# First layer's left-over columns from step 58 on, accumulators cleared and the input maximum taken ahead of the ranks, and the rank sum by halvings

## The chip, the cores and the metric

The kernel runs on one core of one Trainium2 chip. The metric is the device time of the whole program in microseconds (us); less is better. The engines of the core are named as in the profile: PE (matmul, with PEld for its weight loads), DVE (vector), ACT (scalar), POOL (GpSimd) and SP, which here only issues DMAs. They run their own instruction streams and meet in semaphores.

## The reference

A graph network of 6250 nodes with 64 features and 206250 edges sorted by destination, four layers. What matters of it:

```
h = relu(layernorm(x))
for i in range(4):
    msg  = concat([h[src], h[dst]]) @ WM + bM
    mean = segment_sum(msg, dst) / deg;  mx, mn = segment_max / segment_min of msg
    var  = relu(segment_sum(msg*msg, dst)/deg - mean*mean);  std = sqrt(var)
    agg  = concat([mean, mx, mn, std, var, s])            # s: the segment sum
    hu   = (concat([h, agg, agg*amp, agg*att]) @ WU + bU) / sqrt(n)
    hm   = leaky_relu(batchnorm(hu) @ Wmix + bmix)
    h    = relu(batchnorm(hm + h)) + h
out = x + h
```

## The kernel before, in words

**Prologue.** For each of 6250 nodes (125 partitions x 50 tiles) the kernel finds where its edges begin, gathers windows of up to 64 sources (L908), and sorts them twice on DVE (L1195 to L1201). One edge of each node per block of 125 source nodes goes to the *dense* part. What is left over is a list of sources for each node. The nodes are then ranked by how many left-over sources they have: a one-hot `onehot` of the count (L1289), PE products with it, a running sum in `before` (L1295), an addition of the second products (L1314), a product with the one-hot (L1315), and a sum over the 68 bins (L1316) give `rank_i`. Then POOL scatters the 50 tiles of lists, `PAYB`, to `pos_d` by rank (L914), waits for them, loads them back in order as `lists` (L918), reads two loop bounds into registers and enters the loop over the layers.

**A layer.** PE makes the messages of all nodes, `T` (L1833). ACT copies them out, squares them and writes high parts into `split` (L625 to L700), and issues their store as `table` (L742). `split` needs two blank rows, which SP loads after the semaphore `t_ps` counts 1 (L513). The dense part then runs over 13 chunks of 482 columns; a chunk is 50 steps, taken in 13 quads of 4 steps. In a quad PE multiplies (L1887, L1899), ACT takes absolute values (L656) and DVE takes a running maximum and minimum (L1458, L1467). In the first layer alone DVE also makes the one-hot matrices `BK` (L1494) from numbers that SP loads (L473), and SP stores them (L498) for the later layers.

**The left-over columns.** Beside the dense part 457 columns in 166 groups of one to three are worked off in each layer. POOL gathers a column from `table` into a ring of 5 groups (L952). ACT multiplies it by its mask (L675), and DVE takes maximum and minimum (part 0: L1530, L1531) and, 6 steps later (`SUM_LAG`), adds the masked rows (part 1: L1535). Part 1 frees the slot: POOL waits on `joined` before it gathers the group five places on. In which step DVE and ACT come to a group is set by `group_at(g, span)`: the columns are spread evenly over the steps of a span, counted in steps over all chunks. `FIRST_SPAN` is the span of the first layer, `COL_SPAN` of the others. The accumulators of the later half of the tiles, `late`, are cleared by POOL (L935 to L937), the others by ACT (L736). At the quad in which the span of the first layer begins, DVE waits for `lists` and makes `masks` from it (L1572, L1575).

**The end of a layer's dense part.** After the last `joined` POOL stores the last share of accumulators to `left` (L944), waits, and gathers them by rank (L995); with the first of these the node part begins (L1670).

## Time and profile before

| what | value |
|---|---|
| device time, median of 3 runs | 3762.94 us (3759.68 to 3765.64) |
| the profiled execution, first to last instruction (span) | 3753.1 us |
| median less that span | 9.8 us |
| DVE busy over the span | 3027.9 us, 81% |
| PE busy over the span | 3045.5 us, 81% |
| POOL busy over the span | 2264.2 us, 60% |
| first gather of a column / node part of the first layer begins | 449.66 us / 1186.16 us |

The profile is one execution. The time of the profiled execution itself outside its span is not recorded; the median of the runs stands 9.8 us above the span. The shares are means over a prologue, four layers and an end, and tell little of one stretch: the rows further down are of stretches.

### The profile page before, as it was taken

How to read it: one execution, taken by the hardware profiler on the slowest of the kernel's cores; microseconds unless marked ns; L12 is line 12 of the kernel's file. 1: busy time of each engine (PE TensorE's matmuls, PEld its weight loads, DVE VectorE, ACT ScalarE, POOL GpSimd, SP SyncE). 2: the span in 40 equal slices, each digit the busy share in tenths (PEclk: the TensorE clock that was granted, in tenths of full speed). 3: DMA queues.
4: the chain of work that ended last, by engine and by line, in shares of the span. 5: the costliest groups of instructions: out<-in, count | busy, mean ns of one | idle time of the engine just before them, and what ended most of it. 6: DMA issues, size and time to landing. Idle time of an engine off the chain costs nothing.

```text
span 3753.1 us, 84273 instructions
## 1 busy us (share of the span) xinstructions
PE 3045.5 (81%) x26848; PEld 1805.3 (48%) x26848; DVE 3027.9 (81%) x5955; ACT 1821.6 (49%) x4172; POOL 2264.2 (60%) x2221
## 2 busy tenths in 40 slices
PE   0044798888787899999988799999978799999976
PEld 0022344444445755555547545555557455545564
DVE  6599788888887798888877788888877888888875
ACT  3301344444443665555545555555545655555544
POOL 6400757777775157777764177777761477777650
PEclk9997898989998999999999899999999999999987
DMA  7001887777787056666673266666670465666640
GB/s 220 18 0 30 268 272 251 258 255 257 259 287 276 20 177 187 193 187 198 207 247 100 70 189 193 186 189 198 214 240 21 138 196 188 189 199 202 235 151 35
DMA packets 237978, 675.71 MB, mean 180 GB/s; under 512 B 83871, under 2 KB 101003, under 8 KB 234827
## 3 DMA queue, kind: packets, MB, share of 16 engines
q1 hardware_dynamic: 126673, 426.42, 34.4%
q0 software_dynamic: 78400, 192.26, 17.6%
q10 hardware_dynamic: 32618, 54.15, 4.2%
q14 instruction: 222, 1.81, 0.1%
q8 instruction: 65, 1.06, 0.1%
HBM read 523.47 MB, written 153.60 MB: 180 GB/s over the span
## 4 chain that ended last, share of the span: by engine, by line
issue 28%; DVE 21%; POOL 19%; DMA 16%; PE 10%; ACT 5%; DVEq 1%; ACTq 1%; POOLq 0%; SPq 0%
POOL rows L952 16%; DMA rows<-table,lists 13%; PE bank L1985 3%; DVE scr L1458 3%; DVE accL L1535 3%; DVE scr L1467 2%; POOL accL L908 1%; DMA RE<-by_chunk 1%; PE bank L1899 1%; PE bank L1970 1%; DVE accL L1531 1%; DVE RE L1239 1%; ACT bank L656 1%; POOL accL L995 1%; DVE accL L1195 1%
## 5 line engine op out<-in xcount | busy, mean ns | idle before, releaser
L952 POOL DMA_INDIRECT rows<-table,lists x1828 | 1873.9, 1025 | 671.9 <-issue 514.5
L1899 PE MATMUL bank<-RE,split 125*64 125x482 bf16 x15600 | 1728.4, 371 | 27.4 <-ACT scr L632 25.3
L1899 PEld LDWEIGHTS bank<-RE,split 125*64 125x64 bf16 x15600 | 896.8, 111 | 761.8 <-issue 44.0
L1887 PE MATMUL bank<-RE,split 127*64 127x482 bf16 x7800 | 924.2, 373 | 206.1 <-DVE scr L1467 180.7
L656 ACT ACTIVATE bank<-bank 128x964 f32<-128x964 f32 x624 | 576.2, 923 | 647.7 <-DVE scr L1458 636.8
L675 ACT ACTIVATE split<-rows,masks 128x128 f32<-128x128 f32 x1828 | 597.0, 390 | 546.9 <-DMA rows<-table,lists 283.4
L1887 PEld LDWEIGHTS bank<-RE,split 127*64 127x64 bf16 x7800 | 433.8, 111 | 611.0 <-DVE scr L1467 248.1
L1458 DVE TENSOR_TENSOR scr<-scr,bank 128x964 f32<-128x964 f32 x624 | 691.8, 1109 | 36.5 <-ACT scr L651 16.7
L1467 DVE TENSOR_TENSOR scr<-scr,bank 128x964 f32<-128x964 f32 x624 | 691.2, 1108 | 5.6 <-ACT bank L656 3.0
L1530 DVE TENSOR_TENSOR accL<-accL,rows 128x192 f32<-128x192 f32 (+2 forms) x664 | 225.5, 340 | 341.3 <-DMA rows<-table,lists 329.8
L1535 DVE TENSOR_TENSOR accL<-accL,split 128x384 f32<-128x384 f32 (+2 forms) x664 | 343.6, 518 | 33.2 <-ACT split L675 31.7
L995 POOL DMA_INDIRECT accL<-left,nid x200 | 195.2, 976 | 86.3 <-issue 59.7
L1531 DVE TENSOR_TENSOR accL<-accL,rows 128x192 f32<-128x192 f32 (+2 forms) x664 | 221.9, 334 | 0.0
L914 POOL DMA_INDIRECT pos_d<-accL,nid x50 | 54.1, 1082 | 230.5 <-DVE nid L1320 215.5
L935 POOL MEMSET accL<- 128x3328 f32 x4 | 11.5, 2872 | 285.0 <-DVE tallest L1435 283.9
L1494 DVE TENSOR_SCALAR RE<-RE,col 128x2410 bf16<-128x2410 bf16 x130 | 120.7, 929 | 15.2 <-DMA RE<-by_chunk 14.9
L1985 PE MATMUL bank<-W,rows 128*125 128x192 f32 x624 | 122.3, 334 | 0.0
L1670 DVE TENSOR_TENSOR rows<-bank,accL 125x256 f32<-125x256 f32 x100 | 42.5, 425 | 95.4 <-PE bank L1958 57.2
L1985 PE MATMUL bank<-W,RE 128*125 128x192 f32 x576 | 110.6, 328 | 0.9 <-ACT RE L818 0.9
L651 ACT COPY scr<-bank 128x964 f32<-128x964 f32 x52 | 50.0, 961 | 107.3 <-DVE aggb L1476 91.2
L1985 PEld LDWEIGHTS bank<-W,rows 128*125 128x125 f32 x624 | 101.7, 192 | 0.2
L1985 PEld LDWEIGHTS bank<-W,RE 128*125 128x125 f32 x576 | 90.8, 187 | 1.3 <-issue 1.2
(292 smaller groups left out, 2650.2 us busy)
## 6 DMA issues: line engine op xcount, KB each, us to landing
RE<-ohd SPq DMA_DIRECT2D x395, 602.5 KB
RE<-by_chunk SPq DMA_DIRECT2D x130, 602.5 KB
ohd<-RE SPq DMA_DIRECT2D x130, 602.5 KB, 4.4
rows<-table,lists POOLq DMA_INDIRECT x1828
left<-accL POOLq DMA_DIRECT2D x20, 1280.0 KB
dense_d<-scr ACTq DMA_DIRECT2D x104, 241.0 KB
split<-dense_d ACTq DMA_DIRECT2D x16, 625.0 KB, 5.9
table<-accL SPq DMA_DIRECT2D x18, 448.0 KB
```

Of the source, the lines that this page charges most:

```text
L656: nc.scalar.activation(got, got, ACT.Abs).then_inc(S["g_abs"], 1)
L675: ins = nc.scalar.activation(masked_rows[:, g % GM_RING * GC + k, :], ring[:, b * GC + k, :], ACT.Copy, scale=masks[:, m:m + 1])
L952: nc.gpsimd.indirect_dma_start(ring[:, b * GC + k, :], None, table, bass.IndirectOffsetOnAxis(ap=lists[:, c:c + 1], axis=0)).then_inc(col_ ...
L995: nc.gpsimd.indirect_dma_start(Lv[:, a, j, :], None, left, bass.IndirectOffsetOnAxis(ap=rank_i[:, i:i + 1], axis=0)).then_inc(l_ld[j // 5] ...
L1458: nc.vector.tensor_tensor(top, top, got, ALU.max).then_inc(S["g_top"], 1)
L1467: nc.vector.tensor_tensor(low, low, got, ALU.min).then_inc(S["g_used"], 1)
L1530: nc.vector.tensor_tensor(acc[:, :, 2 * D:3 * D], acc[:, :, 2 * D:3 * D], got[:, :, 0:D], ALU.max)
L1531: nc.vector.tensor_tensor(acc[:, :, 3 * D:4 * D], acc[:, :, 3 * D:4 * D], got[:, :, 0:D], ALU.min).then_inc(S["tops"], 1)
L1535: nc.vector.tensor_tensor(acc[:, :, 0:2 * D], acc[:, :, 0:2 * D], masked_rows[:, g % GM_RING * GC:g % GM_RING * GC + w, :], ALU.add).then_ ...
L1887: ins = nc.tensor.matmul(pair_bank(i, k)[half(k), 0:CH], split[0:NP + 2, k, q, 0:D], columns_of(k, NP + 2), start=q == 0, stop=q == 2)
L1899: ins = nc.tensor.matmul(SB[h * D:(h + 1) * D, 0:CH], split[0:NP, k, q, h * D:(h + 1) * D], columns_of(k, NP), start=k == 0 and q == 0, st ...
L1985: ins = nc.tensor.matmul(u, aggT[j % 2][a][:, c * NP:(c + 1) * NP], W[:, W_U + c * 192:W_U + (c + 1) * 192], start=False, stop=a == 1 and ...
```

## The change

1. `FIRST_SPAN` goes from (80, 630) to (58, 632).
2. The three clears of `late` for the first layer move from after the load of `lists` to before the wait for the ranks; in the loop they stand under `If(l > 0)`. The two register loads of POOL move from behind the load of `lists` to ahead of the wait for the scatters, and the wait for `lists` out of the loop.
3. `PAYB` moves from the accumulator's memory to that of `lists` itself.
4. `fallers`, `heights` and the maximum of `hT` (L1327 to L1330) move from behind the ranks to ahead of the last window wait. The signal `t_ps` moves ahead of the running sums.
5. The small work on `tops_f` on one partition moves behind the ranks.
6. The sum over 68 bins is two additions of halves and a reduction of the last 17 bins.

```diff
-FIRST_SPAN = (80, 630)
+FIRST_SPAN = (58, 632)
...
-        PAYB = accL[:, 9600:9600 + TILES * PAY].bitcast(I32).rearrange("p (t f) -> p t f", f=PAY)
+        PAYB = lists[:, :].rearrange("p (t f) -> p t f", f=PAY)
...
+            late = acc3[:, HALF:TT, :]
+
+            def clear_late(at):
+
+                for k, (o, n, v) in enumerate(((0, 2 * D, 0.0), (2 * D, D, -HUGE), (3 * D, D, HUGE))):
+                    nc.gpsimd.memset(late[:, :, o:o + n], v).then_inc(S["cleared"], 1)
+                    wait(pool, "cleared", at + k + 1)
+
+            pool.wait_ge(S["hot_done"], 1)
+            clear_late(0)
             pool.wait_ge(S["rank_done"], 1)
             pool.wait_ge(S["paid"], 1)
             for i in range(TILES):
                 nc.gpsimd.indirect_dma_start(pos_d, bass.IndirectOffsetOnAxis(ap=rank_i[:, i:i + 1], axis=0),
                                              PAYB[:, i, :], None).then_inc(S["sc_pos"], 16)
-            pool.wait_ge(S["sc_pos"], 16 * TILES)
-
-            nc.gpsimd.dma_start(lists[:, :], pos_d.rearrange("(p t) f -> p (t f)", t=RT)).then_inc(S["pos_ld"], 16)
             pool.wait_ge(S["turns_done"], 1)
             more = pool.value_load(extra[0:1, 0:1], min_val=0, max_val=E // ROUND)
             rest = pool.value_load(turns[0:1, 0:1], min_val=0, max_val=REST)
+            pool.wait_ge(S["sc_pos"], 16 * TILES)
+
+            nc.gpsimd.dma_start(lists[:, :], pos_d.rearrange("(p t) f -> p (t f)", t=RT)).then_inc(S["pos_ld"], 16)
+            pool.wait_ge(S["pos_ld"], 16)
 
             with pool.Fori(0, LAYERS) as l:
 
-                cleared = [0]
...
-                wait(pool, "raise_v", l * RAISING + 2)
-                late = acc3[:, HALF:TT, :]
-                cleared_by(nc.gpsimd.memset(late[:, :, 0:2 * D], 0.0))
-                cleared_by(nc.gpsimd.memset(late[:, :, 2 * D:3 * D], -HUGE))
-                cleared_by(nc.gpsimd.memset(late[:, :, 3 * D:4 * D], HUGE))
-                pool.wait_ge(S["pos_ld"], 16)
+                with pool.If(l > 0):
+                    wait(pool, "raise_v", l * RAISING + 2)
+                    clear_late(l * 3)
                 wait(pool, "tab_st", (l + 1) * (16 * TABLE_STORES))
...
             for g in range(5):
+                if g == 4:
+                    dve.wait_ge(S["ld_wab"], 32)
+                    nc.vector.tensor_scalar(fallers[:, :, :], WAB[:, :, :], -MARGIN, 0.0, ALU.mult, ALU.max)
+                    step(nc.vector.memset(heights[:, :], 0.0))
+                    dve.wait_ge(S["h0_ev"], HALF)
+                    step(nc.vector.tensor_reduce(heights[:, 0:1], hT[:, :], AX.X, ALU.max))
                 dve.wait_ge(win_g[g], FOUND)
...
+            dve.wait_ge(S["paid"], 1)
+            nc.vector.nop().then_inc(S["t_ps"], 1)
...
             step(nc.vector.tensor_scalar(tops_f[0:1, :], upto, 1.0 / P, 0.5 - 0.5 / P, ALU.mult, ALU.add))
+            for k in range(SCAN_CHUNKS):
+                dve.wait_ge(S["ps2"], k + 1)
+                r = slice(k * SCAN, (k + 1) * SCAN)
+                step(nc.vector.tensor_tensor(before[:, r], before[:, r], bank[k][:, 0:SCAN], ALU.add))
+            step(nc.vector.tensor_tensor(before, before, onehot, ALU.mult))
+            for n in (BT // 2, BT // 4):
+                step(nc.vector.tensor_tensor(before[:, 0:n], before[:, 0:n], before[:, n:2 * n], ALU.add))
+            step(nc.vector.tensor_reduce(c2[:, 0:TILES], before[:, 0:BT // 4].rearrange("p (c i) -> p i c", i=TILES), AX.X, ALU.add))
...
-            step(nc.vector.tensor_reduce(c2[:, 0:TILES], before.rearrange("p (c i) -> p i c", i=TILES), AX.X, ALU.add))
...
-            dve.wait_ge(S["paid"], 1)
-            dve.wait_ge(S["ld_wab"], 32)
-            nc.vector.tensor_scalar(fallers[:, :, :], WAB[:, :, :], -MARGIN, 0.0, ALU.mult, ALU.max)
-            step(nc.vector.memset(heights[:, :], 0.0))
-            dve.wait_ge(S["h0_ev"], HALF)
-            step(nc.vector.tensor_reduce(heights[:, 0:1], hT[:, :], AX.X, ALU.max))
-            nc.vector.nop().then_inc(S["t_ps"], 1)
```

How the instructions stand, first on DVE around the ranks (`nid` holds the ranks; `scr` and `accL` hold the sums). Before:

```order
L1309 TENSOR_SCALAR round_number<-scr 1x64
L1310 CAST turns<-scr 1x1
L1314 TENSOR_TENSOR accL<-accL,bank 128x425 x8
L1315 TENSOR_TENSOR accL<-accL 128x3400
L1316 TENSOR_REDUCE scr<-accL 128x50
L1317 CAST nid<-scr 128x50
L1318 TENSOR_SCALAR scr<-nid 128x50
L1319 TENSOR_SCALAR scr<-nid 128x50
L1320 SCALAR_TENSOR_TENSOR nid<-scr 128x50
L1323 TENSOR_LOAD extra
```

The same place with the change:

```order
L1309 TENSOR_SCALAR scr<-accL 1x64
L1313 TENSOR_TENSOR accL<-accL,bank 128x425 x8
L1314 TENSOR_TENSOR accL<-accL 128x3400
L1316 TENSOR_TENSOR accL<-accL 128x1700
L1316 TENSOR_TENSOR accL<-accL 128x850
L1317 TENSOR_REDUCE scr<-accL 128x50
L1318 CAST nid<-scr 128x50
L1319 TENSOR_SCALAR scr<-nid 128x50
L1320 TENSOR_SCALAR scr<-nid 128x50
L1321 SCALAR_TENSOR_TENSOR nid<-scr 128x50
L1175 TENSOR_SCALAR scr<-scr 1x64
```

The small work on one partition now follows the ranks, and two additions stand ahead of the reduction.

Next on DVE, the place where the first layer's columns are opened (L1572 before is L1575 with the change; each is followed by the making of `masks` and then by part 0 of the first column). Before, in the eighth quad of the second chunk:

```order
L1458 TENSOR_TENSOR scr<-scr,bank 128x964
L1494 TENSOR_SCALAR RE<-RE,col 128x2410
L1467 TENSOR_TENSOR scr<-scr,bank 128x964
L1458 TENSOR_TENSOR scr<-scr,bank 128x964
L1494 TENSOR_SCALAR RE<-RE,col 128x2410
L1467 TENSOR_TENSOR scr<-scr,bank 128x964
L1572 CAST first_r<-lists 128x50
L1572 CAST DEGr<-lists 128x50
L1572 CAST CNT<-lists 128x50
```

With the change, in the third quad, before the two halves of the first chunk are merged:

```order
L1477 TENSOR_TENSOR aggb<-scr 128x482
L1479 TENSOR_TENSOR aggb<-scr 128x482
L1461 TENSOR_TENSOR scr<-scr,bank 128x964
L1497 TENSOR_SCALAR RE<-RE,col 128x2410
L1575 CAST first_r<-lists 128x50
L1575 CAST DEGr<-lists 128x50
L1575 CAST CNT<-lists 128x50
```

The opening moved forward by five quads of dense work.

Last on POOL between the window gathers and the layers' loop. Before:

```order
L914 DMA pos_d<-accL,nid 6400x68 x50
L918 DMA lists<-pos_d 128x3400
L920 TENSOR_LOAD extra
L920 ISA x2
L921 TENSOR_LOAD turns
L921 ISA x2
L923 UNCONDITIONAL_BRANCH
L923 ISA
L935 MEMSET accL 128x26x128
```

With the change:

```order
L916 MEMSET accL 128x26x128
L916 MEMSET accL 128x26x64 x2
L924 DMA pos_d<-lists,nid 6400x68 x50
L927 TENSOR_LOAD extra
L927 ISA x2
L928 TENSOR_LOAD turns
L928 ISA x2
L931 DMA lists<-pos_d 128x3400
L934 UNCONDITIONAL_BRANCH
L936 COMPARE_AND_BRANCH
```

The clears stand ahead of the scatters, the register loads ahead of the load of `lists`, and the loop body has one branch more.

## Rows read from the trace of the kernel before

**Rows 1.** Stretch, us; busy PE, PEld, DVE, ACT, POOL; clock; DMA share; GB/s.
```profile
491.80:1149.00 657.20, 545.41 (x4842) 281.36 (x4840) 542.41 (x891) 296.87 (x629) 499.52 (x448) 0.93 0.79 264
```

**Rows 2.** Waits, 440 to 1160 us: us in total, times, longest.
```profile
POOL rows L952 <- DVE accL L1535: 53.2, 34, 25.6
DVE accL L1530 <- DMA rows<-table,lists: 105.5, 64, 5.5
PE bank L1887 <- DVE scr L1467: 95.3, 46, 5.7
```

**Rows 3.** Timeline of POOL: start, us, line, xcount, idle before and its releaser.
```profile
365.22 0.99 POOL L914 DMA_INDIRECT pos_d<-accL,nid  x1 [215.53 <-DVE nid L1320]
438.36 0.58 POOL L918 DMA_DIRECT2D lists<-pos_d  x1 [4.08 <-DMA pos_d<-accL,nid]
440.01 2.87 POOL L935 MEMSET accL<- 128x3328 f32 x1 [1.07 <-issue]
445.10 1.48 POOL L937 MEMSET accL<- 128x1664 f32 x1 [0.15 <-POOL accL L936]
449.66 1.00 POOL L952 DMA_INDIRECT rows<-table,lists  x1 [3.08 <-issue]
453.53 1.42 POOL L952 DMA_INDIRECT rows<-table,lists  x1 [0.30 <-issue]
465.29 0.94 POOL L952 DMA_INDIRECT rows<-table,lists  x1 [0.30 <-issue]
491.81 0.94 POOL L952 DMA_INDIRECT rows<-table,lists  x1 [25.58 <-DVE accL L1535]
1147.52 0.94 POOL L952 DMA_INDIRECT rows<-table,lists  x1 [0.31 <-issue]
1163.73 0.58 POOL L944 DMA_DIRECT2D left<-accL  x1 [15.27 <-DVE accL L1535]
```

**Rows 4.** DMA issues, 300 to 500 us: KB each, median us from issue to landing.
```profile
lists<-pos_d POOLq DMA_DIRECT2D x1, 1700.0 KB, 10.2
```

**Rows 5.** Timeline of DVE.
```profile
151.25 3.79 DVE L1157 COPY_PREDICATED accL<-scr,accL 128x720 int32<-128x720 int32 x4 [9.82 <-DMA accL<-windows,scr]
324.53 1.82 DVE L1266 TENSOR_TENSOR accL<-accL 128x1600 f32<-128x1600 f32 x1
347.00 0.18 DVE L1169 TENSOR_SCALAR scr<-scr 1x64 f32<-1x64 f32 x1
348.88 5.00 DVE L1314 TENSOR_TENSOR accL<-accL,bank 128x425 f32<-128x425 f32 x8
357.65 6.49 DVE L1316 TENSOR_REDUCE scr<-accL 128x50 f32<-128x3400 f32 x1
366.35 0.43 DVE L1327 TENSOR_SCALAR fallers<-WAB 128x512 bf16<-128x512 f32 x1 [1.42 <-issue]
366.83 3.41 DVE L1330 TENSOR_REDUCE heights<-hT 128x1 f32<-128x3125 f32 x1
440.64 2.89 DVE L1494 TENSOR_SCALAR RE<-RE,col 128x2410 bf16<-128x2410 bf16 x1
480.36 0.20 DVE L1572 CAST first_r<-lists 128x50 f32<-128x50 int32 x1
490.74 0.28 DVE L1535 TENSOR_TENSOR accL<-accL,split 128x128 f32<-128x128 f32 x1
1186.16 0.42 DVE L1670 TENSOR_TENSOR rows<-bank,accL 125x256 f32<-125x256 f32 x1 [9.55 <-DMA accL<-left,nid]
```

**Rows 6.** Timeline of ACT.
```profile
141.97 0.26 ACT L601 COPY hT<-bank 128x125 f32<-128x125 f32 x1 [0.35 <-PE bank L1779]
376.06 0.62 ACT L690 CAST split<-accL 125x512 bf16<-125x512 f32 x1 [7.93 <-DMA split<-blank_row]
403.01 0.96 ACT L651 COPY scr<-bank 128x964 f32<-128x964 f32 x1 [14.23 <-issue]
```

**Rows 7.** The page's groups: xcount, busy, mean ns, idle before.
```profile
L935 POOL MEMSET accL<- 128x3328 f32 x4 | 11.5, 2872 | 285.0 <-DVE tallest L1435 283.9
```

More of the change, by code:

```diff
@@ L921, in _ @@
             rest = pool.value_load(turns[0:1, 0:1], min_val=0, max_val=REST)
+            pool.wait_ge(S["sc_pos"], 16 * TILES)
+            nc.gpsimd.dma_start(lists[:, :], pos_d.rearrange("(p t) f -> p (t f)", t=RT)).then_inc(S["pos_ld"], 16)
+            pool.wait_ge(S["pos_ld"], 16)
             with pool.Fori(0, LAYERS) as l:
-                cleared = [0]
-                def cleared_by(ins):
-                    cleared[0] += 1
-                    ins.then_inc(S["cleared"], 1)
-                    wait(pool, "cleared", l * 3 + cleared[0])
-                wait(pool, "raise_v", l * RAISING + 2)
-                late = acc3[:, HALF:TT, :]
-                cleared_by(nc.gpsimd.memset(late[:, :, 0:2 * D], 0.0))
-                cleared_by(nc.gpsimd.memset(late[:, :, 2 * D:3 * D], -HUGE))
-                cleared_by(nc.gpsimd.memset(late[:, :, 3 * D:4 * D], HUGE))
-                pool.wait_ge(S["pos_ld"], 16)
+                with pool.If(l > 0):
+                    wait(pool, "raise_v", l * RAISING + 2)
+                    clear_late(l * 3)
                 wait(pool, "tab_st", (l + 1) * (16 * TABLE_STORES))
@@ L1301, in _ @@
             step(nc.vector.tensor_scalar(tops_f[0:1, :], upto, 1.0 / P, 0.5 - 0.5 / P, ALU.mult, ALU.add))
+            for k in range(SCAN_CHUNKS):
[6 more added lines that the diff above has]
+            step(nc.vector.tensor_reduce(c2[:, 0:TILES], before[:, 0:BT // 4].rearrange("p (c i) -> p i c", i=TILES), AX.X, ALU.add))
+            step(nc.vector.tensor_copy(rank_i[:, :], c2[:, 0:TILES]))
+            nc.vector.tensor_scalar(start_i[:, :], rank_i[:, :], P.bit_length() - 1, None, ALU.arith_shift_right)
+            step(nc.vector.tensor_scalar(win_i[:, :], rank_i[:, :], P - 1, None, ALU.bitwise_and))
+            nc.vector.scalar_tensor_tensor(rank_i[:, :], win_i[:, :], float(RT), start_i[:, :], ALU.mult, ALU.add).then_inc(S["rank_done"], 1)
             rounded(tops_f[0:1, :])
@@ L1310, in _ @@
             nc.vector.tensor_copy(turns[0:1, :], upto_f[0:1, ROUND - 1:ROUND]).then_inc(S["turns_done"], 1)
-            for k in range(SCAN_CHUNKS):
-                dve.wait_ge(S["ps2"], k + 1)
-                r = slice(k * SCAN, (k + 1) * SCAN)
-                step(nc.vector.tensor_tensor(before[:, r], before[:, r], bank[k][:, 0:SCAN], ALU.add))
-            step(nc.vector.tensor_tensor(before, before, onehot, ALU.mult))
-            step(nc.vector.tensor_reduce(c2[:, 0:TILES], before.rearrange("p (c i) -> p i c", i=TILES), AX.X, ALU.add))
-            step(nc.vector.tensor_copy(rank_i[:, :], c2[:, 0:TILES]))
-            nc.vector.tensor_scalar(start_i[:, :], rank_i[:, :], P.bit_length() - 1, None, ALU.arith_shift_right)
-            step(nc.vector.tensor_scalar(win_i[:, :], rank_i[:, :], P - 1, None, ALU.bitwise_and))
-            nc.vector.scalar_tensor_tensor(rank_i[:, :], win_i[:, :], float(RT), start_i[:, :], ALU.mult, ALU.add).then_inc(S["rank_done"], 1)
             dve.wait_ge(S["turns_done"], 1)
```

## The prediction

> **What bounds the kernel now.** I read the waits of the first layer first, since every edit lies before it or in it. Two engines wait there. DVE waits 105.5 us, in 64 pieces, for gathered rows, and PE waits 95.3 us for DVE's minimum, which stands behind those waits in DVE's stream [rows 2]. So neither is the bound. POOL is: from 491.80 to 1149.00 it shows 499.52 us busy with 448 instructions, and between one gather and the next lies a fixed 0.3 us in which it issues. That makes 448 x (1.115 + 0.3) = 634 of 657 us [rows 1, 3]. A gather takes 0.94 us alone (and 1.12 us in the mean). POOL's own waits for DVE in this layer are 53.2 us, and one of them alone is 25.6 us [rows 2]. Next the timeline of POOL shows which: 13 gathers fill the ring of five groups between 449.66 and 466.2, and then POOL stands still until 491.81, because DVE opens the lists only at 480.36 and frees the first slot at 490.74 + 0.28 [rows 3, 5]. This stall lies inside the stretch that POOL bounds, so it is on the path.
>
> The end of the layer hangs on POOL too: last gather at 1147.52, last share stored at 1163.73, gathers by rank behind it, and the node part begins at 1186.16 on a wait for them [rows 3, 5].
>
> **The ranks.** Two edits shorten DVE's way to `rank_i`. The small work on one partition runs from 347.00 to 348.88 and goes behind the ranks: 1.9 us [rows 5]. The reduction takes 6.49 us for 3400 elements. In its place come an addition of 1700 elements, one of 850, and a reduction of 850. An addition of 1600 takes 1.82 us, so 1.95 and 1.0 us; a quarter of the reduction is 1.6 us; together 4.6 us, a gain of 1.9 us [rows 5]. The ranks come 3.8 us earlier, and with them POOL's first scatter, 365.22, and PE's messages [rows 3].
>
> **The chain of POOL up to the first gather.** Scatters, the wait of 4.08 us for their landing and the load of `lists` stay as they are. The load takes 10.2 us to land, from 438.36 to about 448.6 [rows 3, 4]. The clears, 440.01 to 446.58, and the two register loads ahead of them (in the gap of 1.07 us) lie inside that time, and POOL waits a further 3.08 us for the landing [rows 3]. So clearing early gives nothing here: the cost of the removed instructions was hidden behind the load. What is late next is the landing itself. The added branch at the top of the loop stands behind the landing now; I take 0.4 us, between nothing and the whole gap of 1.07 us that the entry and the register loads take today [rows 3]. First gather: 449.66 - 3.8 + 0.4 = 446.3. In later layers the clears wait anyway, 285.0 us over four layers for the maximum (L935), so the branch is hidden [rows 7].
>
> The early clears (some 6.6 us on POOL) now lie beside DVE's running sums. Today one one-hot compare beside the clears took 2.89 us (L1494 at 440.64), where its usual time is 0.9 us. The running sums and additions are another form, with one operand in PSUM, and no row shows them beside a clear. The bounds are 0 and the whole 6.6 us. I take 0: an operation with a PSUM operand is in the layer's loop beside the same clears without a wait on the path of DVE [rows 2, 5]. The Trainium skill (SBUF — State Buffer, "Who interferes with whom" and "SBUF: two separate sides") says that a VectorE operation in a two-port mode, such as a `tensor_scalar`, and a GpSimd operation lock each other out of a shared pair of ports. By it the compare's 2.89 us is explained and the sums are free, so it would leave my 0 as it is.
>
> **The maximum of the input and the blank rows.** `fallers`, `heights` and the maximum take 366.35 to 370.24, 3.9 us [rows 5]. Their new place is before the last window wait, where DVE idles 9.82 us [rows 5]; `hT` is complete at 142.23 [rows 6], so they end near 145.7, ahead of 151.25. Nothing is paid. Behind the ranks DVE is then ready for the first parts 3.8 + 3.9 = 7.7 us earlier by its own work. ACT waits 7.93 us there for the blank rows, which SP loads only after DVE's signal at 370.3 [rows 6]; with the signal ahead of the sums they land before the ranks are known, and ACT is limited by PE's messages. Its cast at 376.06 moves by 3.8 + 7.93 = 11.7 us; DVE, not free before, sets about 10 us. The dense part, with ACT's first copy at 403.01 [rows 6], begins some 10 us earlier. This is not on the path of POOL, yet it decides when the ring's first slot is freed.
>
> **The span.** The lists are opened in the third quad of the second chunk and not in the eighth, about 480.36 less 19 us of dense work, less the 10 us: near 451. They have landed at 448.6 - 3.8 = 444.8. Between opening and the first `joined` lay 10.7 us [rows 5], here the same order of work again: first slot free at about 462. POOL has gathered its 13 columns at 446.3 + 16.9 = 463.2. The stall of 25.6 us is gone but for the usual gap. At first DVE frees groups hardly faster than POOL fills them, and ACT loads weights in that chunk, so I put 3 us of new small waits there (bounds: 0, and the 27.6 us that all the other waits of the layer make, 53.2 - 25.6).
>
> **A cost against it.** In the stall POOL met no compare. The gather at 453.53 took 1.42 us and not 0.94 [rows 3]; over the layer the mean is 1.115 against 0.94, 78 us for some 115 compares, 0.7 us each [rows 1]. In the 25 us that POOL now fills there are five compares, less two that the dense part does before POOL starts; 3 x 0.7 = 2 us. The Trainium skill (SBUF — State Buffer, "SBUF: two separate sides") has such a rule: while VectorE is in a two-port mode GpSimd cannot write descriptors. By it each of these compares costs a gather up to its own 0.9 us, and the sum would be 3 us and not 2.
>
> **The sum.** From the second gather block on POOL's work is what it was, 491.81 to 1148.46 = 656.65 us. Its end becomes 463.2 + 3 + 2 + 656.65 = 1124.9, against 1148.46: 23.6 us earlier. The last group is due at step 632 and not 630, but it has the same six steps to its addition, and the tail (16 us to the store, 22 us to the node part) hangs on it as before. So the node part begins near 1162.6, and what follows does not change. The span becomes 3753.1 - 23.6 = 3729.5. The median stands 9.8 us above the span; I leave that as it is: **3739 us**. Bounds of the unknown terms: new waits 0 to 27.6, clears 0 to 6.6, branch 0 to 1.1, compares 0 to 5.
>
> **Rivals.**
>
> *Pace set by the steps, not by the gathers.* If the dense work itself took 1.2 us a step, POOL's early start would buy only room in a ring of five groups. Then the gain is the dense part's 10 us, less two steps (2.4 us) by which the last group is later: 3755. For it: with the new span there are 0.80 columns to a step against 0.83, so POOL needs 1.13 us a step and comes near to DVE. Against it: DVE's 105.5 us and PE's 95.3 us of idle time in 720 us; DVE has about 1.04 us of work to a step [rows 2]. 12%.
>
> *The clears hold up the running sums.* Then the ranks come 6.6 - 3.8 = 2.8 us later than today, and the stall is gone all the same: the gain is 23.6 - 6.6 = 17, 3746. That part of the change would then not do what it says. 8%.
>
> *Slower: the ring turns more slowly.* A slot is used again after a landing, ACT's mask, six steps and DVE's addition. Today the layer has 166 groups, some 31 turns of the ring behind the stall, 21.2 us each. If rows land later, because gathers, number loads and the stores of one-hots are closer together in the second chunk and after (DMA share 0.79 today [rows 1]), each turn is longer. From 0.8 us a turn the gain is gone; at 1.2 us a turn it is 13 us on the wrong side, 3776. Against it: a turn has only 53.2 - 25.6 = 27.6 us of waits in all, 0.9 us each, so the latency is mostly covered now, and the same bytes in 3% less time raise the share to 0.82. 4%.
>
> **How the numbers follow.** Forecast 76%, steps 12%, clears 8%, slower 4%. The measurement can tell about 0.2%, 7.5 us, from no change. Forecast and clears are faster; steps has its middle at 8 us, on the edge, so half of it is no change, and I add a little from the lower tail of the forecast: faster 0.87, same 0.09, slower 0.04. The range goes from the whole stall with no new cost and a few of the other waits gone (3730) up to the edge of the steps rival (3753).
>
> **What would show it right or wrong.** First scatter at about 361.4, first gather at 446 to 447, and no wait for `joined` above some 5 us behind the thirteenth gather. DVE's longest idle before the window copies still ends near 151. ACT no longer waits for the blank rows. The running sums keep their 1.10 us each. The last gather ends near 1125 and the node part begins near 1163; the gaps of the later layers are as before. Wrong it would be if DVE no longer waits for rows in the first layer (the steps rival), if the gathers' mean rises above 1.2 us, or if POOL's small waits grow beyond 50 us.

## The result and the profile after

The changed kernel takes 3731.13 us (median of 5 executions, 3725.99 to 3739.59). The comparison gives a ratio to the kernel before of 0.9937 [0.9923, 0.9952]: 0.63% or 23.7 us faster. The two medians themselves lie further apart, 3762.56 to 3731.13, and their quotient of 0.9916 falls outside that interval; of the five times of before three are those of the table above, and in four later comparisons its median was 3751 to 3756.5 us. So the ratio is the number to go by. The profiled execution of the changed kernel took 3731.13 us with a span of 3729.4: a time stands 1.7 us above its span, and not 9.8.

First POOL around the ranks and the lists, then at the thirteenth gather and at the end of the layer (timeline: start, us, line, xcount, idle before and its releaser). It answers to [rows 3]. Lines have moved: L924 is the scatter, L931 the load of `lists`, L1538 on DVE the addition that frees a slot.

```profile
336.14 5.96 POOL L916 MEMSET accL<- 128x3328 f32 x3 [187.04 <-DVE accL L1295]
361.95 1.00 POOL L924 DMA_INDIRECT pos_d<-lists,nid  x1 [19.86 <-issue]
...
437.89 0.58 POOL L931 DMA_DIRECT2D lists<-pos_d  x1 [6.54 <-DMA pos_d<-lists,nid]
449.73 0.99 POOL L952 DMA_INDIRECT rows<-table,lists  x1 [11.26 <-issue]
...
465.70 0.94 POOL L952 DMA_INDIRECT rows<-table,lists  x1 [0.30 <-DVE accL L1538]
...
1114.37 0.94 POOL L952 DMA_INDIRECT rows<-table,lists  x1 [0.30 <-issue]
1129.53 0.58 POOL L944 DMA_DIRECT2D left<-accL  x1 [14.22 <-DVE accL L1538]
```

The stall of 25.58 us at 491.81 is gone: the fourteenth gather, at 465.70, follows the one before it by the usual 0.30 us. The first gather has not moved at all (449.73 to 449.66), though the first scatter has, by 3.3 us. Most of what was won there went into the load's start: the wait for the scatters' landing is 6.54 us and was 4.08. The load takes 10.2 us to land in both kernels, and from the landing to the first gather there are now 1.7 us instead of 1.1.

DVE, at the places of [rows 5], and ACT, at those of [rows 6]:

```profile
141.75 3.41 DVE L1156 TENSOR_REDUCE heights<-hT 128x1 f32<-128x3125 f32 x1 [0.45 <-ACT hT L601]
150.69 3.80 DVE L1163 COPY_PREDICATED accL<-scr,accL 128x720 int32<-128x720 int32 x4 [5.53 <-DMA accL<-windows,scr]
...
337.91 1.10 DVE L1303 TENSOR_TENSOR_SCAN accL<-split,accL,bank 128x425 f32<-128x425 f32 x1 [0.16 <-DVE accL L1303]
355.67 3.01 DVE L1316 TENSOR_TENSOR accL<-accL 128x1700 f32<-128x1700 f32 x2
358.71 1.66 DVE L1317 TENSOR_REDUCE scr<-accL 128x50 f32<-128x850 f32 x1
...
448.08 0.21 DVE L1575 CAST first_r<-lists 128x50 f32<-128x50 int32 x1 [2.90 <-DMA lists<-pos_d]
461.01 0.29 DVE L1538 TENSOR_TENSOR accL<-accL,split 128x128 f32<-128x128 f32 x1
...
1150.99 0.43 DVE L1673 TENSOR_TENSOR rows<-bank,accL 125x256 f32<-125x256 f32 x1 [7.98 <-DMA accL<-left,nid]
```

```profile
364.39 0.62 ACT L690 CAST split<-accL 125x512 bf16<-125x512 f32 x1
387.76 0.96 ACT L651 COPY scr<-bank 128x964 f32<-128x964 f32 x1 [9.75 <-issue]
```

The maximum of `hT` lies wholly in DVE's idle time before the window copies, which still start near 151. The scans beside POOL's clears take 1.10 us each. ACT's cast comes at 364.39 without a wait for blank rows, and the dense part begins at 387.76, 15.3 us earlier. DVE opens the lists at 448.08 and even waits 2.90 us for them. The node part begins at 1150.99, 35.2 us earlier than in the trace before.

The waits of the first layer, 440 to 1160 us (in total, times, longest; compare [rows 2]), and the stretch that POOL bounds (columns as in [rows 1]):

```profile
DVE accL L1533 <- DMA rows<-table,lists: 86.3, 60, 6.3
PE bank L1890 <- DVE scr L1470: 74.0, 43, 6.4
POOL rows L952 <- DVE accL L1538: 15.6, 30, 2.6
```

```profile
465.70:1115.60 649.90, 549.87 (x5026) 284.92 (x5024) 557.10 (x904) 302.25 (x632) 504.28 (x449) 0.96 0.82 276
```

POOL waits 15.6 us for slots where it waited 53.2, with none above 2.6. DVE still waits 86.3 us for rows, so POOL is still the tighter of the two: 504.28 us busy and 449 gaps of 0.30 us make 639 of 649.90 us.

The table puts the traces of all runs side by side; the experiments speak of it. Times are us from the span's start, of one profiled execution each. The last column is from the node part of the first layer to the end of the span.

| kernel | ratio to before, 95% | first scatter / first gather | POOL's waits for slots (longest) | mean gather, ns | node part | rest |
|---|---|---|---|---|---|---|
| before | 1 | 365.2 / 449.7 | 53.2 (25.6) | 1115 | 1186.2 | 2566.9 |
| before_again | 1.0007 [0.9992, 1.0022] | 367.4 / 451.8 | 59.2 (22.6) | 1089 | 1180.7 | 2573.0 |
| after | 0.9937 [0.9923, 0.9952] | 362.0 / 449.7 | 15.6 (2.6) | 1125 | 1151.0 | 2578.4 |
| again | 0.9927 [0.9904, 0.9950] | 361.9 / 449.7 | 18.8 (2.0) | 1113 | 1143.8 | 2574.0 |
| span_only | 0.9941 [0.9920, 0.9961] | 364.7 / 447.4 | 22.5 (3.0) | 1110 | 1146.1 | 2570.8 |
| all_but_span | 0.9996 [0.9983, 1.0010] | 361.6 / 450.0 | 33.4 (13.0) | 1103 | 1161.0 | 2577.2 |
| late_dense | 0.9950 [0.9934, 0.9966] | 363.5 / 449.4 | 26.8 (4.4) | 1129 | 1158.1 | 2574.7 |
| clears_in_loop | 0.9915 [0.9898, 0.9931] | 362.5 / 450.5 | 16.4 (2.0) | 1127 | 1152.6 | 2582.0 |
| half_compare | 0.9878 [0.9850, 0.9906] | 367.5 / 454.2 | 20.1 (2.0) | 1057 | 1122.9 | 2577.3 |
| end_622 | 0.9915 [0.9899, 0.9932] | 362.5 / 449.3 | 13.0 (1.9) | 1107 | 1145.1 | 2574.1 |
| end_622_again | 0.9930 [0.9908, 0.9951] | 361.7 / 450.5 | 23.5 (2.9) | 1112 | 1153.5 | 2581.8 |
| one_port | 0.9933 [0.9913, 0.9954] | 361.8 / 444.1 | 72.9 (6.7) | 1015 | 1151.1 | 2580.3 |
| alternate | 0.9917 [0.9902, 0.9931] | 361.2 / 445.2 | 42.3 (4.1) | 1061 | 1148.5 | 2578.1 |
| split_lists | 0.9920 [0.9891, 0.9949] | 361.6 / 449.5 | 16.2 (1.9) | 1099 | 1140.3 | 2573.7 |

Two pairs of rows are the same kernel (before and before_again, after and again), as are end_622 and its repetition. They say how far one trace can be read: the node part differs by 5.5, 7.2 and 8.4 us between executions of one program. What is smaller than that is told by the ratios, or not at all.

### The profile page after: what moved, and what is told of

Same layout as the page of the kernel before. It is cut to its first block, busy times and chain, and to the rows that moved or that the text cites. A ratio compares the mean times of both kernels' runs of the same rounds, so it can differ in the third digit from the quotient of the medians.

```text
span 3729.4 us, 84280 instructions
## 1 busy us (share of the span) xinstructions
PE 3035.2 (81%) x26848; PEld 1789.6 (48%) x26848; DVE 3025.6 (81%) x5957; ACT 1823.6 (49%) x4172; POOL 2278.4 (61%) x2221
## 4 chain that ended last, share of the span: by engine, by line
issue 20%; POOL 13%; DVE 12%; PE 10%; DMA 10%; ACT 4%; DVEq 1%; ACTq 0%; POOLq 0%
POOL rows L952 12%; DMA rows<-table,lists 9%; PE bank L1988 4%; DVE scr L1461 2%; DVE accL L1538 2%; DVE scr L1470 2%; PE bank L1973 1%; PE bank L1902 1%; PE bank L1984 1%; ACT bank L656 1%; ACT scr L828 1%; DVE accL L1534 1%; POOL accL L995 1%; DVEq L411 1%; PE bank L1890 1%
## 5 line engine op out<-in xcount | busy, mean ns | idle before, releaser
L1461 DVE TENSOR_TENSOR scr<-scr,bank 128x964 f32<-128x964 f32 x624 | 693.9, 1112 | 24.9 <-ACT scr L651 12.2
L1470 DVE TENSOR_TENSOR scr<-scr,bank 128x964 f32<-128x964 f32 x624 | 693.6, 1112 | 6.5 <-ACT bank L656 3.6
L1538 DVE TENSOR_TENSOR accL<-accL,split 128x384 f32<-128x384 f32 (+2 forms) x664 | 346.1, 521 | 40.7 <-ACT split L675 39.5
L916 POOL MEMSET accL<- 128x1664 f32 (+1 forms) x12 | 23.6, 1963 | 471.9 <-DVE tallest L1438 283.8
L1497 DVE TENSOR_SCALAR RE<-RE,col 128x2410 bf16<-128x2410 bf16 x130 | 119.5, 920 | 17.4 <-DMA RE<-by_chunk 15.5
L806 ACT ACTIVATE accL<-rows 125x128 f32<-125x128 f32 x100 | 31.2, 312 | 119.7 <-DVE rows L1677 119.7
```

The costliest lines, as they stand in the source:

```text
L1461: nc.vector.tensor_tensor(top, top, got, ALU.max).then_inc(S["g_top"], 1)
L1470: nc.vector.tensor_tensor(low, low, got, ALU.min).then_inc(S["g_used"], 1)
L1538: nc.vector.tensor_tensor(acc[:, :, 0:2 * D], acc[:, :, 0:2 * D], masked_rows[:, g % GM_RING * GC:g % GM_RING * GC + w, :], ALU.add).then_ ...
```

## The experiments

### The span alone, and everything but the span

span_only is the kernel before with one line changed:

```diff
-FIRST_SPAN = (80, 630)
+FIRST_SPAN = (58, 632)
```

> The kernel before with the new span alone. In the kernel after, the first layer's node part began 35.2 us earlier than before (1150.99 against 1186.16), and POOL's waits for a freed slot fell from 53.2 to 15.6 us. If the span does nearly all of it, here: first gather at 449.7 as before, lists opened near 461, first slot freed near 472, so a stall of about 6 us behind the thirteenth gather in place of 25.6; the other waits about 15 us in place of 27.6; node part near 1155 to 1160, that is 26 to 31 us earlier; time 26 to 31 us below the kernel before. Rival: the small waits fell only because the dense part ran further ahead (15 us earlier start); then they stay near 27 us here and the gain is 17 to 19 us, node part near 1168.

all_but_span is the changed kernel with that line taken back.

> The kernel after with the old span (80, 630). If the early dense part matters only through the time at which the first slot is freed: lists opened near 465 (480.36 less 15), first slot freed near 476, a stall of about 9.5 us, the other waits near 27 us as before: node part near 1170, gain about 16 us. If the small waits fall with the early start of the dense part: node part near 1158, gain about 28 us. If the ranks and the early clears bought time by themselves, the first gather would be 2 to 3 us earlier than 449.7; I expect 449 to 450.

Measured: 0.9941 for the span alone, 0.9996 for all the rest. The two gains, 0.59% and 0.04%, make the change's 0.63%. The wait itself shows the same thing. First POOL of span_only, 440 to 1160 us, then POOL's gathers of all_but_span with more than a gap before them:

```profile
POOL rows L952 <- DVE accL L1535: 22.5, 41, 3.0
```

```profile
450.03 1.00 POOL L952 DMA_INDIRECT rows<-table,lists  x1 [11.57 <-issue]
...
480.39 0.94 POOL L952 DMA_INDIRECT rows<-table,lists  x1 [13.03 <-DVE accL L1538]
...
488.39 0.94 POOL L952 DMA_INDIRECT rows<-table,lists  x1 [3.02 <-DVE accL L1538]
```

With only the rest of the change the stall shrinks from 25.58 to 13.03 us, because the dense part starts earlier; with only the span it goes altogether, and with it the gain is complete. So the gain is the span's. Of span_only a gain of 26 to 31 us was expected, and the ratio gives 22. Its node part came at 1146.1, earlier than the 1155 to 1160 expected.

The expectation for all_but_span missed: 16 us at least were forecast from the halved stall, and the ratio gives 1.5, with an interval, [0.9983, 1.0010], that leaves room for 6. In its trace the node part is 19.7 us earlier than in before_again, which its median doesn't bear out: that execution, 3740.0 us, was the fastest of ten with a median of 3748.9. A part of the difference may be lost behind the first layer, where the traces with the new prologue are some 7 us longer (below); the rest is open.

### The dense part back in its old place, and the clears

late_dense puts `fallers`, `heights`, the maximum of `hT` and the signal `t_ps` of the changed kernel back behind the ranks.

> The kernel after with the maximum of the input and the signal for the blank rows put back behind the ranks. Theory (the dense part's own DMAs, started 15 us earlier, hold up the landing of the scatters, 6.54 us wait against 4.08): here the dense part starts only some 4 us earlier than before (ACT's first copy near 399), the scatters' wait is back near 4 us, the lists load is issued near 435 and the first gather comes at 446 to 447. The lists are opened near 457 and the first slot is freed near 468, so a stall of about 4 us; node part 1151 to 1156. Rival (the first gather is late for another reason, the added branch or the moved buffer): first gather stays at 449 to 450.

Its ACT and POOL (timeline; the first row of POOL is its last scatter):

```profile
375.94 0.62 ACT L690 CAST split<-accL 125x512 bf16<-125x512 f32 x1 [10.04 <-DMA split<-blank_row]
402.53 0.96 ACT L651 COPY scr<-bank 128x964 f32<-128x964 f32 x1 [13.86 <-issue]
```

```profile
432.04 1.15 POOL L924 DMA_INDIRECT pos_d<-lists,nid  x1 [0.30 <-issue]
436.74 0.58 POOL L931 DMA_DIRECT2D lists<-pos_d  x1 [3.56 <-DMA pos_d<-lists,nid]
449.41 1.00 POOL L952 DMA_INDIRECT rows<-table,lists  x1 [12.09 <-issue]
```

The wait for blank rows is back, 10.04 us, and the dense part begins at 402.53 as before. The 15 us of dense work that the edit brings are therefore real; in the time they are 0.9950 against 0.9937 and 0.9927, within the intervals.

The first gather comes at 449.4, where the rival had it and not the theory (446 to 447). The scatters do change with the dense part. With it late, the stretch from the first scatter to the load's issue is 73.25 us (73.1 in before, 72.8 in before_again, 71.3 in span_only); with it early it is 74.5 to 76.7 us in after, again, all_but_span, clears_in_loop, end_622, end_622_again and split_lists. The DMA share between 362 and 436 us is 0.68 in before and 0.78 in after. But the traffic alone does not set it. In half_compare, one_port and alternate (below) the dense part is early too, and the stretch is 73.9, 70.2 and 69.8 us: what differs in them is the compares beside the scatters. So the stretch goes with what DVE and the DMAs do beside it, and how much is whose was not separated. In late_dense the shorter stretch is offset by a first scatter 1.5 us later than in after and by a load that lands in 11.0 us instead of 10.2.

clears_in_loop puts the clears, POOL's two register loads and the wait for `lists` of the changed kernel back where they stood, and removes the branch:

```diff
-            pool.wait_ge(S["hot_done"], 1)
-            clear_late(0)
...
-                with pool.If(l > 0):
-                    wait(pool, "raise_v", l * RAISING + 2)
-                    clear_late(l * 3)
+                wait(pool, "raise_v", l * RAISING + 2)
+                clear_late(l * 3)
+                pool.wait_ge(S["pos_ld"], 16)
```

> The kernel after with the clears of the first layer, the two register loads and the wait for the lists put back where they were, and no branch. Theory (the clears lie under the 10.2 us of the lists load): first gather at 449 to 450 as in the kernel after, time the same as the kernel after within 0.2%; layers 1 to 3 as in the kernel before if the branch costs anything. Rival (the early clears bought time): first gather 3 us or more later, node part 3 us or more later.

```profile
437.61 0.58 POOL L926 DMA_DIRECT2D lists<-pos_d  x1 [5.42 <-DMA pos_d<-lists,nid]
439.83 2.87 POOL L916 MEMSET accL<- 128x3328 f32 x1 [1.64 <-issue]
...
444.92 1.48 POOL L916 MEMSET accL<- 128x1664 f32 x1 [0.15 <-POOL accL L916]
450.47 1.08 POOL L949 DMA_INDIRECT rows<-table,lists  x1 [4.06 <-issue]
```

The clears end at 446.4 and POOL waits 4.06 us more: they lie inside the load's landing, as forecast, and the ratio of 0.9915 shows no loss from putting them back. The landing of the load of `lists` itself, of clears_in_loop and then of the changed kernel:

```profile
DMA to landing us min/median/max: 11.8/11.8/11.8
```

```profile
DMA to landing us min/median/max: 10.2/10.2/10.2
```

So the load of clears_in_loop landed at 449.4 and that of the changed kernel at 448.1, and the first gathers follow 1.1 and 1.7 us later. It is so in every trace: 1.1 us in the four without the branch (before, before_again, span_only, clears_in_loop), 1.7 us in all ten with it. The branch, together with the entry into the loop that now stands behind the landing, costs 0.6 us, once.

The scans of clears_in_loop take 1.10 us without a clear beside them, as in the changed kernel with one: the running sums pay nothing.

```profile
339.00 1.10 DVE L1300 TENSOR_TENSOR_SCAN accL<-split,accL,bank 128x425 f32<-128x425 f32 x1 [0.16 <-DVE accL L1300]
```

### What a compare costs the gathers

half_compare compares only the first half of each 2410 numbers (the other half of `BK` is zeroed once, ahead of the scans, so a part of the one-hot matrices is left out):

```diff
-nc.vector.tensor_scalar(BK[b], VB[g % 2], answers, always,
+nc.vector.tensor_scalar(BK[b][:, 0:GB // 2], VB[g % 2][:, 0:GB // 2], answers, always,
```

> The kernel after with only the first half of each one-hot matrix compared (one operand of 1205 columns in place of 2410; the other half stays zero, so the one-hot matrices and what is computed with them are incomplete) and one memset more ahead of the dense part. It asks what the compares cost POOL. Theory: a compare holds up the gather beside it, so the mean gather of the first layer, 1.12 us against 1.00 in the later ones, falls to about 1.06, and as POOL bounds the layer its stream of 457 gathers gets some 25 us shorter (657 to 665 us now, 632 to 640 then), though DVE gains 45 us. Rival 1: the mean stays at 1.12 (the loads and stores of the one-hots make the gathers slow): stream unchanged. Rival 2: DVE bounds the layer: stream 45 us shorter.

Groups by line, 440 to 1165 us: xcount, busy and mean ns, idle before.

```profile
L952 POOL DMA_INDIRECT rows<-table,lists x457 | 483.0, 1057 | 159.9 <-issue 139.9 <-DVE accL L1539 20.1
L1498 DVE TENSOR_SCALAR RE<-RE,col 128x1205 bf16<-128x1205 bf16 x118 | 71.9, 609 | 18.5 <-DMA RE<-by_chunk 18.3
```

The same rows of the changed kernel:

```profile
L952 POOL DMA_INDIRECT rows<-table,lists x457 | 514.3, 1125 | 160.2 <-issue 144.6 <-DVE accL L1538 15.6
L1497 DVE TENSOR_SCALAR RE<-RE,col 128x2410 bf16<-128x2410 bf16 x117 | 107.5, 919 | 6.8 <-DMA RE<-by_chunk 6.6
```

DVE's waits for rows in half_compare:

```profile
DVE accL L1534 <- DMA rows<-table,lists: 76.6, 52, 4.6
```

The compare falls by 310 ns, the gathers by 31.3 us in all, and the stretch from the first gather to the last from 664.6 to 632.0 us. That is what a layer bound by POOL's own work would show, at the lower end of the 632 to 640 expected. It is no proof by itself, since DVE's compares also became 35.6 us shorter in all. What speaks for POOL is that DVE still waits 76.6 us for rows while POOL waits 20.1 us for slots, and the next run. The time follows, 0.9878 (from two executions) against 0.9915 to 0.9937.

one_port goes the other way. The compare reads its numbers as five rows of 482 at a pitch of 484 elements, which is the same work in another form (it is made on end_622, below). The numbers also land as five pieces:

```diff
-VB = [back[:, b * GB:(b + 1) * GB] for b in range(STREAM, STREAM + 2)]
+pitch = CH + 2
+VB = [... [[pitch, RING], [1, CH]] ... for k in range(2)]
```

> end_622 with the numbers that the compare reads laid out as five runs of 482 at a pitch of 484, and its result unbroken as before. Nothing else of the work changes. The Trainium skill (SBUF - State Buffer, Who interferes with whom; VectorE: DVE Perf Modes, What auto-detection actually checks) says that a tensor_scalar whose outermost dimension is odd on one side and even on the other does not use the shared ports. Theory: the compare then takes 1.3 to 1.5 us and not 0.91, no longer holds up the gathers, their mean in the first layer falls from 1.11 to about 1.00, and the stream of 457 gathers from 652 to 605 to 620 us; DVE has some 53 us more to do in the layer of the 86 us that it waits for rows, so it comes close to being the bound: gain 25 to 45 us on end_622. Rival 1 (the mean is not the compares' ports but their number loads): mean unchanged, no gain. Rival 2 (the number loads get slow, since they now land in pieces of 964 bytes): DVE's wait for the loads grows beyond 30 us from 7 and takes the gain. Rival 3 (DVE becomes the bound): stream 630 or more with POOL's waits for slots above 40 us.

```profile
L954 POOL DMA_INDIRECT rows<-table,lists x457 | 463.6, 1015 | 208.4 <-issue 135.5 <-DVE accL L1540 72.9
L1499 DVE TENSOR_SCALAR RE<-RE,col 128x2410 bf16<-128x2410 bf16 x119 | 180.9, 1520 | 18.3 <-DMA RE<-by_chunk 18.3
```

Its DVE waits for rows, in the same stretch:

```profile
DVE accL L1535 <- DMA rows<-table,lists: 10.5, 11, 1.6
```

The mean gather falls to 1015 ns, close to the 0.99 to 1.01 us of the later layers, which make no compares, and the compare takes 1520 ns. The Trainium skill (VectorE: DVE Perf Modes, "What auto-detection actually checks") lets such an operation use two ports only with outermost dimensions that are both even or equal; the five rows of the source are neither. The Trainium skill (SBUF — State Buffer, "SBUF: two separate sides") has GpSimd locked out of the shared pair, and unable to write descriptors, while VectorE runs in a two-port mode. Both agree with these two rows. DVE waits 18.3 us for the numbers, 7.8 in end_622, so their landing in pieces is not what matters. But POOL's saving of some 42 us turns into 72.9 us of waits for slots: DVE has hardly any waits for rows left (10.5 us), so it is DVE that bounds the layer now, and the time is the same as with the fast compare. This also settles the question left by half_compare. DVE's compares are some 70 us longer in all, yet the stretch from the first gather to the last is 661.9 us, where end_622 has 652.1 and end_622_again 662.1. So DVE had room before, and was not the bound. Here the load of `lists` is issued at 431.97 and the first gather comes at 444.05, some 5 us earlier than in end_622 (437.54 and 449.3) after nearly the same start of the scatters: the form of the compares beside the scatters reaches them too.

alternate has every second compare in the one form and the rest in the other, to find a point between the two bounds.

> end_622 with only every second compare in the form of one_port (1.52 us, beside which the gathers ran on) and the others as before (0.9 us, each costing POOL some 0.5 us). Theory (the layer is bound by the slower of two streams that differ by little): POOL saves half of 457 x (1.109 - 1.013) = 44 us, that is 22 us, and DVE takes half of 115 x 0.6 = 69 us, that is 35 us, out of the 86 us that it waited for rows. Mean gather 1.06, POOL's waits for slots 20 to 40 us, stream 635 to 645 us against 652 and 662 of end_622, node part 12 to 20 us earlier, time 3705 to 3718. Rival (DVE is already so near that any longer compare is paid at once): stream 650 or more, waits above 45 us, time as end_622.

Mean gather 1061 ns, waits for slots 42.3 us, ratio 0.9917 against 0.9915 and 0.9930 of end_622. The expected 12 to 20 us are not there, and the rival is nearer, with 656.9 us from the first gather to the last: what POOL saves, 21 us, comes back as waits. A mean compare of 1223 ns already takes the slack that DVE had.

### The end of the span

end_622 gives the changed kernel `FIRST_SPAN = (58, 622)`: the columns end ten steps sooner, so that the tail behind the last gather overlaps dense work.

> The kernel after with FIRST_SPAN = (58, 622), so 0.81 columns to a step and not 0.80, and 28 steps of dense work behind the last column instead of 18. If POOL bounds the layer and its small waits come from chunk borders: stream the same, 657 to 665 us, last addition 10 us or less after the last gather in place of 14, node part up to 4 us earlier, time 0 to 4 us less. If a denser span brings POOL's small waits back (15.5 us and 18.7 us now, 27.6 before): stream 5 to 10 us longer, time the same or 5 us more.

Run again in another set of runs:

> end_622 once more beside the two made from it, for the difference on the same chip: stream of the first layer 650 to 660 us, mean gather 1.10 to 1.12, time 0.991 to 0.993 of before.

0.9915 [0.9899, 0.9932] and 0.9930 [0.9908, 0.9951], with node parts at 1145.1 and 1153.5. Both intervals overlap that of the change. If the ten steps bring anything, it is too small to tell here.

### The load of the lists in two

split_lists (on end_622) loads the later half of `lists` first and lets POOL start on it:

```diff
+            nc.gpsimd.dma_start(lists[:, HALF * PAY:], by_row[:, HALF * PAY:]).then_inc(S["pos_hi"], 16)
+            nc.gpsimd.dma_start(lists[:, 0:HALF * PAY], by_row[:, 0:HALF * PAY]).then_inc(S["pos_ld"], 16)
+            pool.wait_ge(S["pos_hi"], 16)
...
```

> end_622 with the load of the lists in two parts, the later half of the tiles first, which is all that the first 14 groups need; POOL waits for the second part only before group 14. It moves the first gather alone. Theory: the first gather comes 3 to 5 us earlier (445 to 447), but DVE opens the lists no earlier than 447 to 449 and frees the first slot near 460, so POOL waits 1 to 3 us there and the node part comes 1 to 3 us earlier: not to be told from end_622 in the time. If the landing is slow because of what else is under way at that time and not because of its size, the first gather stays at 449.

```profile
438.31 0.58 POOL L932 DMA_DIRECT2D lists<-pos_d  x1 [6.49 <-DMA pos_d<-lists,nid]
438.88 0.58 POOL L933 DMA_DIRECT2D lists<-pos_d  x1
449.47 1.01 POOL L956 DMA_INDIRECT rows<-table,lists  x1 [10.01 <-issue]
```

The landings of the two halves, the first for which POOL waits, then the other:

```profile
lists<-pos_d POOLq DMA_DIRECT2D x1, 850.0 KB, 9.5
```

```profile
lists<-pos_d POOLq DMA_DIRECT2D x1, 850.0 KB, 12.9
```

Half the bytes land hardly sooner: 9.5 us for the first 850 KB, where the whole 1700 KB take 10.1 to 12.6 us in the other thirteen traces (10.2 in before [rows 4]). The load was issued 0.8 us later than in end_622, and the first gather stays at 449.5, as the second part of the expectation has it.

### The two kernels once more

> The kernel after once more, for the spread. In its trace layers 1 to 3 were 12 us longer together than in the trace of before (gather streams of 602.6, 607.8 and 608.7 us against 600.0, 604.2 and 602.3). If that is the spread from one execution to the next, the streams here lie anywhere between 600 and 609 us and the other three kernels of this call scatter likewise, with no relation to whether they have the added branch. If the added branch or the moved code costs it, again, all_but_span and late_dense show some 4 us more per layer than span_only.

> The kernel before once more, for its spread. The trace of before had the node part of the first layer at 1186.16 and gather streams of 600.0, 604.2 and 602.3 us in layers 1 to 3; four kernels with the added branch had 599 to 603, 607.6 to 608.1 and 606.0 to 608.7, one without it 598.9, 606.6 and 605.8. If the first trace was only a fast execution in the later layers, here layers 2 and 3 are near 606 each and the first layer's node part lies between 1175 and 1186. If the branch costs 2 us a layer, they are 604 or less again.

again gave 0.9927 [0.9904, 0.9950], before_again 1.0007 [0.9992, 1.0022]. They are the measure of spread in the table above. In before_again the stall is 22.64 us and all waits for slots 59.2 us: without the stall that is 36.6 us, where the trace on which the prediction rests had 27.6.

## Why the prediction was right, and where its steps were not

The direction, the size and the mechanism hold: POOL bounds the first layer (its waits beside DVE's, half_compare and one_port), the gain is the stall that the earlier span removes (span_only against all_but_span), and the small edits are worth next to nothing. The forecast of 3739 us is 8 us above the median, inside the range of 3730 to 3753. The gain was put at 23.6 us; the ratio gives 23.7. The span of the profiled execution was forecast at 3729.5 and is 3729.4. That closeness is luck: it is made of terms that missed and cancelled.

Held, by the prediction's own steps:
- The ranks: the halved sum takes 3.01 + 1.66 = 4.67 us, forecast 4.6; the first scatter comes at 361.95, forecast 361.4.
- The clears beside the scans cost nothing, and they had cost nothing behind the load (clears_in_loop).
- The maximum of the input is hidden before the window copies; ACT's cast comes at 364.39, forecast 376.06 - 11.7 = 364.4.
- First slot free at 461.30, forecast about 462. No wait for a slot above 2.6 us behind it.
- DVE still waits for rows, so the "steps" rival is out; it would have given 3755. (The 1.04 us of DVE work to a step that it was weighed with come out nearer 0.99: 542.41 us over some 550 steps [rows 1].) The "clears" rival fell with the 1.10 us scans, and the "ring" rival with waits of 15.6 us instead of more than 27.6.

Missed:
- *First gather, forecast 446.3, measured 449.73.* The step was: scatters, wait and load "stay as they are", so 3.8 us earlier ranks make a 3.4 us earlier gather. The scatters did not stay. From the first of them to the load's issue there are 75.9 us instead of 73.1, which is most of the miss. Another 0.5 us is the first scatter itself (361.95 for 361.4), and 0.2 us the branch and the loop entry, 0.6 where 0.4 was put. The load's landing is the same, 10.2 us. late_dense shows that the longer stretch goes with the early dense part, and one_port that the compares have a share in it. The same step erred in the dense part, put at 10 us earlier: it is 15.3. ACT's cast moved by the 11.7 us forecast, and from there to ACT's first copy there are 23.4 us instead of 27.0; DVE did not hold it back as assumed.
- *Small waits, forecast 27.6 + 3, measured 15.6.* I took the waits of one trace as a constant and added to them. Behind the fortieth gather POOL waits 22.4 us in before and 32.3 in before_again, but 12.2 in after, 17.4 in again, 15.0 in span_only and 16.3 in all_but_span. end_622_again, however, has 23.5 there and end_622 only 12.7, two executions of one program. So these waits move by some 10 us by themselves; that the change lowers them is likely, and which edit does it is open.
- *Compares, forecast + 2, measured + 4.8.* The price of 0.7 us each was the whole stretching of the gathers divided by the compares. But the later layers, with no compares, show means of 0.99 to 1.00 us against 0.94: some 25 us of the stretching belong to something else. What is left, 457 gathers at 1089 to 1125 less 997 ns, is 42 to 58 us, or 0.35 to 0.5 us for each compare; in half_compare it is 27 us, 0.23 us for each of its shorter ones. The + 4.8 can all be spread, which between executions of before alone is 1115 to 1089 ns, 12 us.
- *The layer's end, forecast 1162.6, measured 1150.99.* It is the sum: + 3.4 for the first gather, - 15.0 for waits, + 2.8 for compares, - 2.0 for the tail (36.6 us from last gather to node part, 38.6 before) and - 0.8 not placed.
- *"What follows does not change."* In this pair of traces 11.5 us come back after the first layer. Part is the trace of before, the shortest rest of all at 2566.9. Yet all eleven traces with the new prologue or most of it (2573.7 to 2582.0) lie above all three with the old (2566.9 to 2573.0), by 7 us in the mean, and but for split_lists they show 2 to 9 us more of stretched gathers in the three later layers than the mean of the old ones. No experiment was aimed at it; clears_in_loop only excludes the branch. It stays open whether a few us are lost there.
- *The median stands 9.8 us above the span.* It was no constant: every time on record stands 1.7 to 2.2 us above its own span, so the profiled execution of before must itself have been some 8 us below the median. With 2.1 in place of 9.8 the forecast would have been 3731.6; this is nearly the whole distance from 3739 to the median.

No variant that does the whole work beats the changed kernel by more than the intervals. end_622, split_lists and clears_in_loop (0.9915 to 0.9930) stand level with it.

## What to carry to other kernels

Look for the engine whose busy time and fixed gaps fill the stretch, then for the longest single wait inside that stretch: removing it with the span alone gave 22 us for a stall of 25.6, and shortening the compares that stretched its instructions shortened the stretch by as much as the instructions. Halving the stall without the span gave nothing clear of the noise, so a wait's length is what a change can win and not what it must. Work that was hidden anyway (the clears) moved nothing. A stretching of instructions should be compared with the same instructions in a stage without the suspected disturber before it is divided by the number of disturbances. And a single profiled execution is worth some 7 us in 3750 here: compare a span with the time of its own execution, not with the median.

## What the runs showed of the hardware

- The DMA of `lists`, written over 128 partitions from POOL's queue under the traffic of the dense part, landed in 10.1 to 12.6 us for 1700 KB (thirteen traces). Cut in two, the first 850 KB landed in 9.5 us and the other, issued 0.57 us later, in 12.9. That half the bytes save so little was not expected.
- From the landing of that DMA to POOL's first gather there were 1.1 us in the four traces without the branch, and 1.7 us in the ten with the branch and the loop entry behind the landing.
- A compare of 2410 bf16 numbers took 919 ns from a flat row and 1520 ns from five rows at a pitch of 484; the slower form left the gathers beside it at 1015 ns, beside the faster one they took 1089 to 1129. By the difference to the 997 ns of the later layers, which have no compares, the price of one fast compare to the gathers is estimated at 0.35 to 0.5 us, about half the compare's own length.
- Three clears of 5.96 us in all beside DVE's scans with an operand in PSUM changed nothing in the scans: 1.10 us with and without.
